# An attention and feed-forward kernel: another way to the condition vector, and another order of the work inside an attention step

### Which function is being tuned?

```python
x = rotate(x, condB_theta, condB_phi)                 # per group of 4 features, sines and cosines of two angles
emb = silu(sin_emb(timestep)) @ W_ada + b_ada         # [512] @ [512, 1024]
scale, shift = split(emb, 2)
x = layer_norm(x) * (1.0 + scale) + shift
q, k, v = x @ Wq + bq, x @ Wk + bk, x @ Wv + bv       # 16 heads of 32
scores = where(mask, -inf, q @ k.T / sqrt(32) + attention_bias)
ctx = softmax(scores) @ v
x = x + (ctx @ Wo + bo)
x = x + gelu2(layer_norm(x) * g2 + beta2) @ W1 ... @ W2
...                                                    # adapter with an expert, layer norm, a stencil; S = D = 512, F = 2048
```

### Which lines change?

- The condition: ScalarE scales tiles 0 and 2 of W_ada by their silu columns into `ada_sums`, VectorE adds tiles 1 and 3 scaled in the same way, and TensorE sums over the partitions with a column of ones: 16 products in place of 32, and behind the turns of x in place of ahead of them.
- The opening: ScalarE does the sine, silu and rotation ahead of rounding the first parts of Wq and Wk, which are now loaded behind x on the SyncE queue; VectorE and GpSimd take the low parts later; the warm-up products are 46, 0, 4, 8, 4, 0 in place of 24, 2, 2, 6, 2, 2.
- The rows of the condition are spread ahead of step 0, through the two banks of the turns, in place of steps 3 and 4.
- A step: TensorE sums context and spreads behind the second turn, and no longer has jobs behind the first; jobs of queries, keys and values are no longer halved. VectorE takes all four maxima before it copies the turned head 1; ScalarE copies turned heads 2 and 3 behind the four exponents.

```diff
-WARM_UP = (24, 2, 2, 6, 2, 2)
+WARM_UP = (46, 0, 4, 8, 4, 0)
-V_AT = ((0, 0),), ((0, 1),), ((1, 0), (1, 1)), ((1, 2), (1, 3))
+V_AT = ((0, 1),), ((0, 2),), ((1, 1),), ((1, 2),)
-QK_AT = {1: (((2, 0), (2, 1)), ((2, 3), (3, 0))), 2: (((5, 0), (5, 1)), ((6, 0), (6, 2))), 3: (((8, 0), (8, 1)), ((9, 0), (9, 1)))}
+QK_AT = {1: ((2, 1), (3, 1)), 2: ((5, 1), (6, 1)), 3: ((8, 1), (9, 1))}
-OA_AT = (((7, 1), (10, 0), (10, 3), (11, 1)), ((12, 0), (12, 3), (13, 2), (14, 1)))
+OA_AT = (((7, 1), (10, 1), (11, 1), (12, 1)), ((12, 3), (13, 1), (14, 1), (14, 3)))
...
             @block.sync
+                for which, (out, name) in enumerate(((raw_q, "wq"), (raw_k, "wk"))):
+                    sp.dma_start(out[:, 0, :], a[name][:, 0, :]).then_inc(first_in[which], 16)
                 for k in range(DT):
                     sp.dma_start(w_ada[:, k, :], a["L1_cond_W_ada"][k * P:(k + 1) * P]).then_inc(ada_in[k], 16)
...
             @block.vector
+                for i in range(2):
+                    k = HX * i + 1
+                    dve.wait_ge(ada_in[k], 16)
+                    dve.wait_ge(ada_scaled, i + 1)
+                    v.scalar_tensor_tensor(ada_sums[:, i, :], w_ada[:, k, :], silu[:, k:k + 1], ada_sums[:, i, :], ALU.mult,
+                                           ALU.add).then_inc(ada_summed, 1)
...
                         bias_and_max(s, i)
-                        if i == 1 and s:
-                            take_turned(s - 1, 1)
-                        if i == 2 and s:
-                            invert(s - 1)
                         if i == GH - 1:
+                            if s:
+                                invert(s - 1)
                             spoil(s)
-                            if s >= 2:
-                                take_ctx(s - 2)
+                            if s:
+                                take_turned(s - 1, 1)
                         others(s, i)
+                    if s >= 2:
+                        take_ctx(s - 2)
...
             @block.scalar
-                for which, (out, name) in enumerate(((raw_q, "wq"), (raw_k, "wk"))):
-                    act.dma_start(out[:, 0, :], a[name][:, 0, :]).then_inc(first_in[which], 16)
...
                 for t in range(T):
+                    if t in (0, HX):
+                        act.wait_ge(waved, 3)
+                        act.wait_ge(ada_in[t], 16)
+                        nc.scalar.activation(ada_sums[:, t // HX, :], w_ada[:, t, :], ACT.Identity, scale=silu[:, t:t + 1]).then_inc(ada_scaled, 1)
...
                         exponent(s, i)
-                        if s and i < GH - 1:
-                            take_turned(s - 1, (0, 2, 3)[i])
-                        if i == GH - 1 and s >= 2:
+                        if s and i == 0:
+                            take_turned(s - 1, 0)
+                        if i == 1 and s >= 2:
                             copy_recip(s - 2)
...
+                        if s == 0 and i < 2:
+                            copy_row(i)
+                    if s:
+                        for head in (2, 3):
+                            take_turned(s - 1, head)
...
             @block.tensor
-                pe.wait_ge(waved, 3)
-                for k in range(DT):
-                    pe.wait_ge(ada_in[k], 16)
-                    for m in range(2 * DT):
-                        last = nc.tensor.matmul(ps_cond[:, m:m + 1], w_ada[:, k, m * P:(m + 1) * P], silu[:, k:k + 1],
-                                                start=(k == 0 and m == 0), stop=(k == DT - 1 and m == 2 * DT - 1))
-                last.then_inc(cond_summed, 1)
                 for j in range(T):
                     keep_warm(WARM_UP[1 + j])
...
                 keep_warm(WARM_UP[-1])
+                pe.wait_ge(shared.ident_made, 5)
+                for i in range(2):
+                    pe.wait_ge(ada_summed, i + 1)
+                    for m in range(2 * DT):
+                        last = nc.tensor.matmul(ps_cond[:, m:m + 1], ada_sums[:, i, m * P:(m + 1) * P], ones[:, :],
+                                                start=(i == 0 and m == 0), stop=(i == 1 and m == 2 * DT - 1))
+                last.then_inc(cond_summed, 1)
...
+                for n in range(2):
+                    cond_row(n)
                 for s in range(STEPS):
                     scores(s)
-                    if s >= 2:
-                        context(s - 2)
-                        spread(s - 2)
                     for i in range(GH):
                         if s:
                             turn(s - 1, i)
-                        jobs(s, i)
+                        if i == 1 and s >= 2:
+                            context(s - 2)
+                            spread(s - 2)
+                        if i:
+                            jobs(s, i)
```

More of the change, by code:

```diff
@@ L96 @@
 JOB_V = (2, 3, 4, 5)
[L97 to L100, removed]
+JOB_QK = {1: 6, 2: 8, 3: 11}
+JOB_OA = ((10, 13, 14, 15), (16, 17, 18, 19))
+JOB_O, JOB_H = range(20, 24), range(24, 28)
 OUTPUT_GROUPS = [range(GROUPS // 2), range(GROUPS // 2, GROUPS - 1), range(GROUPS - 1, GROUPS)]
 EARLY_STAGES = len(OUTPUT_GROUPS) - 1
-V_AT = ((0, 0),), ((0, 1),), ((1, 0), (1, 1)), ((1, 2), (1, 3))
+V_AT = ((0, 1),), ((0, 2),), ((1, 1),), ((1, 2),)
 V_TAKEN = ((0, 3), (1, -1), (1, 3), (2, -1))
 WEIGHTS_ROUNDED_AT, Q_SPLIT_AT = ((1, 0), (1, 2)), (1, 3)
-QK_AT = {1: (((2, 0), (2, 1)), ((2, 3), (3, 0))), 2: (((5, 0), (5, 1)), ((6, 0), (6, 2))), 3: (((8, 0), (8, 1)), ((9, 0), (9, 1)))}
-QK_ROUNDED = {1: ((2, 2), (3, 1)), 2: ((5, 2), (6, 3)), 3: ((8, 2), (9, 2))}
-QK_TAKEN = {1: ((2, 3), (3, 2)), 2: ((5, 3), (7, -1)), 3: ((8, 3), (9, 3))}
-ROWS_AT, ROWS_TAKEN = ((3, 3), (4, 1)), ((4, 0), (4, 2))
-OA_AT = (((7, 1), (10, 0), (10, 3), (11, 1)), ((12, 0), (12, 3), (13, 2), (14, 1)))
-OA_TAKEN = (((7, 3), (10, 2), (11, 0), (11, 3)), ((12, 2), (13, 1), (13, 3), (14, 3)))
+QK_AT = {1: ((2, 1), (3, 1)), 2: ((5, 1), (6, 1)), 3: ((8, 1), (9, 1))}
+QK_TAKEN = {g: tuple((s, 3) for s, _ in QK_AT[g]) for g in QK_AT}
+OA_AT = (((7, 1), (10, 1), (11, 1), (12, 1)), ((12, 3), (13, 1), (14, 1), (14, 3)))
+OA_TAKEN = (((7, 3), (10, 3), (11, 3), (12, 3)), ((13, -1), (13, 3), (14, 3), (15, -1)))
 O_FIRST_AT = (STEPS - 1, 1)
 W1_ROUND_AT = (((5, 0), (6, -1), (6, 0), (6, 2)), ((9, 0), (9, 2), (10, 0), (10, 2)),
-               ((11, 1), (11, 3), (12, 0), (12, 2)), ((13, 0), (13, 2), (14, 0), (14, 2)))
-W1_SPLIT_AT = {0: (9, 10), 1: ((9, 1), (10, -1), (10, 1), (10, 3)), 2: ((11, 2), (12, -1), (12, 1), (12, 3))}
+               ((11, 1), (11, 2), (12, 0), (12, 2)), ((13, 0), (13, 2), (14, 0), (14, 2)))
+W1_SPLIT_AT = {0: (9, 10), 1: ((9, 1), (10, -1), (10, 1), (11, -1)), 2: ((12, -1), (12, 1), (12, 2), (13, -1))}
 MASKS_FROM, POOL_HEADS = 2, (0, 1)
-BO_AT = 5
+BO_AT = 2
 def job_q(g):
@@ L242, in attention @@
         full = probs[:, SLOTS_FULL:SLOTS_FULL + DT, :]
+        ada_sums = full.rearrange("p a b -> p (a b)").rearrange("p (i n) -> p i n", i=2)
         normed, divisors = [probs[:, j, :] for j in range(T)], [probs[:, T + j, 0:P] for j in range(T)]
@@ L270, in attention @@
         shift_made, residual_chain, residual_made = sem("shift_made"), sem("residual_chain"), sem("residual_made")
+        rows_filled, rows_copied = sem("rows_filled"), sem("rows_copied")
         mask_made, bias_masked = sem("mask_made"), sem("bias_masked")
@@ L380, in _ @@
                 g_.memset(minus[:, :], -1.0).then_inc(shared.ident_made, 1)
+                g_.memset(ones[:, :], 1.0).then_inc(shared.ident_made, 1)
                 def inverse_deviation(n):
@@ L412, in residual @@
                     g_.tensor_tensor(x1[:, t, :], x1[:, t, :], cond_rows[:, 1, :], ALU.add).then_inc(residual_made, 1)
-                pool.wait_ge(shared.ident_made, 4)
+                pool.wait_ge(shared.ident_made, 5)
+                for t in range(T):
+                    inverse_deviation(t)
                 pool.wait_ge(first_rounded, 2)
                 g_.tensor_tensor(wk[1][:, 0, :], raw_k[:, 0, :], wk[0][:, 0, :].bitcast(F32), ALU.subtract).then_inc(first_split_k, 1)
-                for t in range(T):
-                    inverse_deviation(t)
                 pool.wait_ge(x_hi, 1)
@@ L493, in _ @@
                         v.bn_aggr(moments[:, t, :], stats[:, t, :]).then_inc(stats_made, 1)
+                for i in range(2):
[4 more added lines that the diff above has]
+                                           ALU.add).then_inc(ada_summed, 1)
+                dve.wait_ge(first_rounded, 1)
+                v.scalar_tensor_tensor(wq[1][:, 0, :], raw_q[:, 0, :], DH ** -0.5, wq[0][:, 0, :].bitcast(F32),
+                                       ALU.mult, ALU.subtract).then_inc(first_split_q, 1)
                 dve.wait_ge(cond_summed, 1)
@@ L721, in copy_row @@
                 def copy_row(n):
-                    act.wait_ge(job_filled, JOB_ROWS[n] + 1)
-                    nc.scalar.copy(cond_rows[:, n, :], job_bank(JOB_ROWS[n])[:, :]).then_inc(job_taken, 1)
```

(41 more changed lines are left out.)

8 lines of the change are left out of this document (3 added, 5 removed).

### What did one profiled run look like?

One profiled execution on the slowest core, in us unless ns is written; L12 is line 12 of the kernel. 1 busy time (PEld: TensorE's weight loads), 2 busy tenths in 40 slices (PEclk: granted clock), 3 DMA queues, 4 the chain that ended last, 5 costly groups with the idle time before them and its releaser, 6 DMA issues. The chain is left out here.

```text
span 327.9 us, 5483 instructions; the slowest of 8 cores (320.6 to 327.9 us)
## 1 busy us (share of the span) xinstructions
PE 282.7 (86%) x2062; PEld 214.0 (65%) x2062; DVE 207.5 (63%) x461; ACT 153.7 (47%) x304; POOL 98.3 (30%) x108
## 2 busy tenths in 40 slices
PE   8499989939777887779778859999999999899894
PEld 8399657726565655555445538988888887687531
DVE  3350664471657867665777859268878379594784
ACT  2450665462674665644556743366646412312222
POOL 1160120490049995232003103000000001754751
PEclk9755999987999999989799999999999999999999
DMA  7999993560554743318203000088421700000004
GB/s 113 324 289 314 326 340 127 141 244 2 184 202 100 265 154 127 92 42 297 90 9 121 2 0 2 9 263 289 151 71 56 284 6 0 33 2 33 27 7 128
DMA packets 14185, 43.16 MB, mean 132 GB/s; under 512 B 1336, under 2 KB 1860, under 8 KB 11856
## 3 DMA queue, kind: packets, MB, share of 16 engines
q1 hardware_dynamic: 13872, 42.30, 39.4%
q10 hardware_dynamic: 288, 0.52, 1.1%
HBM read 41.75 MB, written 1.05 MB: 130 GB/s over the span
## 5 line engine op out<-in xcount | busy, mean ns | idle before, releaser
L698 ACT ACTIVATE at_probs<-at_probs,at_neg_max 128x512 f32<-128x512 f32 x64 | 46.4, 725 | 43.6 <-DVE at_neg_max L553 43.4
L1038 PE MATMUL shared<-h_hi,weights 128*128 128x512 f32 (+1 forms) x152 | 41.9, 360 | 0.3 <-PEq L327 0.3
L1537 PE MATMUL ff_acc<-weights,ff_act_hi 128*128 128x512 f32 x128 | 42.0, 409 | 0.0
L553 DVE CUSTOM_DVE_ANT_0 at_probs<-shared,at_probs 128x512 f32<-128x512 f32 x48 | 32.2, 684 | 12.7 <-PE shared L867 5.3
L882 PE MATMUL at_ps_p<-padded,at_probs 128*128 128x128 f32 x256 | 36.5, 278 | 2.8 <-ACT at_probs_t L708 1.5
L398 POOL TENSOR_TENSOR at_probs<-at_probs,at_masked_add 128x512 f32<-128x512 f32 x28 | 32.0, 1174 | 21.1 <-DMA at_probs<-in_fside_Bx16xSxS 21.1
L882 PEld LDWEIGHTS at_ps_p<-padded,at_probs 128*128 128x128 f32 x256 | 29.4, 142 | 13.5 <-issue 9.2
L708 ACT COPY at_probs_t<-at_ps_p 128x512 f32<-128x512 f32 x47 | 27.3, 581 | 21.8 <-PE at_ps_p L882 21.5
L828 PE MATMUL at_ps_m<-weights 128*128 128x512 f32 x108 | 31.4, 423 | 4.8 <-DVE at_q_lo L523 4.0
L1038 PEld LDWEIGHTS shared<-h_hi,weights 128*128 128x128 f32 x152 | 27.0, 188 | 5.0 <-issue 0.5
L1537 PEld LDWEIGHTS ff_acc<-weights,ff_act_hi 128*128 128x128 f32 x128 | 23.4, 189 | 6.0 <-issue 1.4
(11 more groups left out here) (252 smaller groups left out, 583.7 us busy)
## 6 DMA issues: line engine op xcount, KB each, us to landing
at_probs<-in_fside_Bx16xSxS SPq DMA_DIRECT2D x16, 1024.0 KB, 6.3
raw<-in_L_cond_W SPq DMA_DIRECT2D x4, 1024.0 KB, 7.5
at_w_ada<-in_L_cond_W_ada SPq DMA_DIRECT2D x4, 512.0 KB, 12.0
at_raw_b<-in_L_cond_W SPq DMA_DIRECT2D x2, 1024.0 KB, 8.8
ff_raw<-in_L_cond_W SPq DMA_DIRECT2D x2, 1024.0 KB, 6.8
at_probs<-in_x SPq DMA_DIRECT2D x2, 512.0 KB, 10.4
at_probs_t<-in_L_cond_Wv SPq DMA_DIRECT2D x1, 1024.0 KB, 17.2
at_rows<-in_attention_rows SPq DMA_DIRECT2D x1, 1024.0 KB, 19.3
```

Source lines behind the costliest of these rows:

```text
L553: v.tensor_tensor_reduce(tile_of(s, head), ps_s[head][:, :], tile_of(s, head), -1.0, 3.0e38, ALU.add, ALU.min, neg_max[s % 2][:, head:head ...
L698: nc.scalar.activation(tile_of(s, head), tile_of(s, head), ACT.Exp, scale=-1.0, bias=neg_max[s % 2][:, head:head + 1], accum_out=sums[s % ...
L1038: last = nc.tensor.matmul(shared.banks[i % SCORE_BANKS][:, tokens], lhs, rhs, start=(k == 0 and tokens.start == 0), stop=(k == len(pairs) ...
L1537: last = nc.tensor.matmul(acc[n % 2][:, :], lhs, rhs, start=(i == 0 and k == 0), stop=(i == FT - 1 and k == 2))
```

### How fast was the old version?

| | us |
|---|---|
| three timed runs | 348.11, 335.55, 332.0 |
| median | 335.55 |
| the profiled execution's own time | 329.78 |
| its span, slowest core (cores 320.6 to 327.9) | 327.9 |
| PE busy | 282.7 (86%) |
| DVE busy | 207.5 (63%) |
| ACT busy | 153.7 (47%) |
| POOL busy | 98.3 (30%) |
| DMA moved | 43.16 MB, mean 132 GB/s |

### What was predicted before the run?

It took an opening chain ending in xt, and 16 steps where TensorE is busiest but idle about a fifth of the time, as the bounds: 6 + 11 = 17 us off 334 us gives 317 us, between 306 and 327.

### What happened to the run time?

Change in run time: -8.4%.

The changed kernel took 305.81 us (median of 4 runs, 304.72 to 306.78). The ratio is 0.9161, with a 95% interval of 0.9061 to 0.9262, so the change made the kernel 8.4% faster. Applied to the 335.55 us of before, the ratio gives 307.4 us.

What follows compares the result with a forecast made beforehand.

Steps and rivals of the forecast that it cites:

- The opening, 6 us from a shorter condition behind the turns: Opening: half the condition's passes, placed behind the turns of x, start xt 4 to 7.5 us earlier, say 6.
- The range for xt: End of the opening: xt starts at 27.5 to 31 us in place of 35.18, last normalised tile at 22 to 23.
- nothing behind xt would get longer: Behind the opening: no stretch after xt takes longer, so the gain of about 6 us is kept.
- The steps, 11 of 19.4 us of TensorE's waits: The 16 steps: of TensorE's 19.4 us of waits for maxima, context bank and low queries, 11 are counted as gained.
- the maxima stand behind VectorE's copy of turned head 1: Steps: TensorE waits 8.7 us for maxima queued behind that VectorE copy; the new order takes the maxima first.
- The context bank gets the length of two turns to come free: Head of a step: TensorE waits 6.7 us for this bank; the new order gives it two turns' time.
- The low queries, 4.0 us: Steps: TensorE waits 4.0 us for the low queries, part of the 19.4 us of waits.
- The rest returns as waits for turned banks: Steps: what is not gained of 19.4 us returns as waits for turned banks, copied later, and for VectorE in the last steps.
- Slower, 345 us, by late copies of turned heads: Late copies hold each of 15 steps by 1.5 us, 22 us; low clock eats the opening's 6 us; chance 0.03 slower.

### Why the forecast had the direction right and the size too small

The forecast was 17 us off, 6 in the opening and 11 in the steps, for 317 us, between 306 and 327; the kernel gained 28 us (333.7 to 305.8), at the very edge of that range.

**The main cause.** ScalarE's order inside an attention step. With that order alone put back, the changed kernel took 330.95 us in place of 305.81, as much as 25 of the gained 28 us. In the old order ScalarE copied turned heads 2 and 3 between its four exponents and the spread reciprocals behind the last. Those turns stand behind whole jobs on TensorE, so ScalarE waited for them (21.5 us in the kernel before, 7.2 us in the changed one), its later exponents slipped, the reciprocals came late (VectorE waited 15.9 us for them), and so the context was taken late and the next scores and context on TensorE too. Now the reciprocals are copied behind the second exponent, and turned heads 2 and 3 behind the fourth. No run separates these two moves; that the late reciprocals were the link is read from the traces.

The gain is not ScalarE's alone. Given to the kernel before by itself, its new order brought a ratio of 0.9887, some 3 us, and VectorE then waited 34.4 us for turned head 1 in place of 21.1. In the changed kernel that wait is 3.1 us, and three things work on it: no job between turns 0 and 1 on TensorE, context and spread behind turn 1, and VectorE's copy behind its maxima. Each put back alone left the wait at 3.1 to 4.1 us on the cores read, and the time at 311.19, 307.19 and 302.12 us: the first costs some 5 us, the other two nothing that is clear of the uncertainty. So ScalarE's order needs company, and the three stand in for one another. That is a reading of single runs: no run kept ScalarE's new order and put back two of the three. New places of the jobs with all the old orders of a step lost even the 5 us of the opening (332.64 us, against 327.68 with the new opening and the whole old step).

The Trainium skill, "PSUM — Partial Sum Buffer", section "Engine vs sequencer instructions", says that the queues of ScalarE, VectorE and GpSimd are strictly first in, first out, and that matrix products start and complete in program order. The traces agree: in the kernel with ScalarE's old order put back, reciprocals that were ready at 97.8 us were copied at 104.09 us, behind two copies that waited for turns.

**Step by step.**

- *The opening, 6 us from a shorter condition behind the turns.* Right in size. The new opening with the old steps took 327.68 us, a ratio of 0.9842, 5.3 us. With only sine, rotation and loads in the new order the time stayed within its uncertainty (ratio 0.9983), xt starting at 34.54 us, so the gain comes with the new condition and its place behind the turns; how much of it is the halved number of products, how much their place and how much the warm-up was not separated. The range for xt (the scaled and shifted x), 27.5 to 31 us, was a little late: it started at 24.9 to 30.0 us on the eight cores, because the last normalised tile was ready at 19.8 to 22.7 us and not at 22 to 23, x having landed earlier than the trace of before could tell. There ScalarE waited for the weights until 11.52 us; in the changed kernel the rotation began at 5.86 us. That nothing behind xt would get longer did not hold: from xt to the first scores it took 9.2 us before and takes 10.6 us on the mean core. On the slowest cores TensorE's clock in that stretch was 1.00 before and is 0.70 now, and the first products of queries and keys take 0.63 us each in place of 0.40; the rows of the condition stand there too, but with only the new opening, where they do not, it was already 10.2 us.
- *The steps, 11 of 19.4 us of TensorE's waits.* The direction was right and the size too small. From the first scores of step 0 to those of step 15 the mean core went from 136.0 to 120.2 us, and what is behind from 146.4 to 143.8: 18.4 us. TensorE's idle time in the steps fell by 11.6 us (24.7 to 13.1), close to the 11, but by luck, as two errors cancel: with one load of W1 moved ahead (see the waits for turned banks below) it was 7.7 us, so 17.0 us of waits could go, and 5.4 came back through a load that the sum did not have. What else the sum left out is TensorE's busy time, 4.2 us less in the steps, 2.3 of it moved ahead of step 0, and the 2.6 us behind the steps, which go away again with ScalarE's old order (146.3 us).
- *Why the steps gain: the maxima stand behind VectorE's copy of turned head 1.* This step failed. With VectorE's old order alone put back the kernel took 302.12 us, a ratio of 0.9074 (0.9013 to 0.9135), no loss at all. In the new step turn 1 comes right behind turn 0, so VectorE finds it early wherever its copy stands: it waited 3.8 us for turned heads there, and 21.1 us in the kernel before. The waits for maxima and context bank were the right waits to name, but the engine named as their releaser was only the last of a chain, and what held the chain was ScalarE's order. The prediction counted ScalarE's later copies of turned heads as a cost only.
- *The context bank gets the length of two turns to come free.* True, and worth little by itself: with the context back ahead of turn 0 the kernel took 307.19 us, an interval that meets that of the changed one.
- *The low queries, 4.0 us.* The wait went, but not by the place of the keys' products alone. In step 2 of the kernel before, their first half waited for the bank that VectorE emptied late in the same step. That step took 15.6 us and takes 8.3 now; with the old places of TensorE's jobs alone put back it took 10.1 us and the wait was 0.2 us. So the places carry 1.8 of these 7.3 us and the other orders the rest. All of the places together carry about 5 us (311.19 us with them put back).
- *The rest returns as waits for turned banks.* TensorE did wait 13.3 us for a turned head, which looks like it. But 9.3 us of that are one wait with another cause. In step 11 VectorE waits for the third quarter of W1 (the first weights of the feed-forward part). Its load stands in SyncE's program behind the load of the bias of step 15, which waits until TensorE's turns within step 10 have freed a slot; everything behind VectorE waits too:

```profile
120.16 0.51 PE L877 MATMUL shared<-at_k_hi,at_q_hi 32*128 32x512 f32 x3
...
120.63 0.43 SPq L345 DMA_DIRECT2D raw<-in_L_cond_W  x1
...
132.39 0.43 DVE L601 CAST weights<-raw 128x512 fp32r<-128x512 f32 x1 [9.89 <-DMA raw<-in_L_cond_W]
...
135.47 1.09 PE L894 MATMUL at_ps_p<-padded,at_probs 128*128 128x128 f32 x4 [9.34 <-DVE at_probs_t L571]
...
136.49 0.80 PE L877 MATMUL shared<-at_k_hi,at_q_hi 32*128 32x512 f32 x3
```

The same places in the kernel before, where the wait is 1.5 us:

```profile
146.66 0.43 SPq L345 DMA_DIRECT2D raw<-in_L_cond_W  x1
...
149.95 0.50 PE L867 MATMUL shared<-at_k_hi,at_q_hi 32*128 32x512 f32 x3
...
155.91 0.43 DVE L593 CAST weights<-raw 128x512 fp32r<-128x512 f32 x1 [1.47 <-DMA raw<-in_L_cond_W]
```

There the load was issued 3.3 us ahead of the scores of step 11, because a job stood behind the last turn of step 10 and was itself held up; now that turn is TensorE's last work of step 10, and the load is issued 0.5 us behind those scores. VectorE wanted it 7.8 us after its issue before (155.91 - 1.47 against 146.66), and wants it 1.9 us after now; it took 9.2 and 11.8 us to arrive. Shorter steps alone do not explain it: with ScalarE's old order put back, step 10 took 10.4 us on the mean core in place of 7.1, and the same wait was still 4.2 to 8.9 us. With that load moved ahead of the last bias the kernel took 296.96 us, 8.8 us less: that much of the steps' gain was given back in the changed kernel.

- *Slower, 345 us, by late copies of turned heads.* It did not happen. From 80 to 120 us TensorE was busy 38.64 of 40 us, and such waits other than the one above make 4 us in all. The 345 us did not follow from its own terms either: 334 us less 19.4 of waits and with 22 us of new ones is 337 us.

### What carries over to other kernels?

When the waits of the busiest engine name one releaser, follow it one engine further before the gain is sized: look in each in-order engine for work that is ready and stands behind a wait for something later, as the reciprocals did on ScalarE. Orders of several engines that depend on each other should be changed and taken away together as well as singly, since here one alone gave 3 us and all together 18, and a change that costs nothing to take away may be standing in for another. When work moves within a step, check which loads are released by it and were just in time: one load in the wrong place of a queue took back 8.8 us.

### What did the runs show of the hardware?

In the kernel with only the new opening, the condition's 32 passes took 3.63 us on three of its cores and 6.82 us on another, from the same instructions. On that slow core TensorE had sat idle for 4.06 us ahead of the turns of the third tile, and its clock then stood at 0.50, the lower of its two levels (1.2 of 2.4 GHz). Its timeline, and its busy time by stretch (length, PE, PEld, DVE, ACT, POOL, clock, DMA share, GB/s):

```profile
22.49 0.55 PE L981 MATMUL shared<-padded,x 128*128 128x128 f32 x3 [4.06 <-ACT x L758]
...
24.86 6.82 PE L988 MATMUL at_ps_p<-at_ones,at_probs 128*128 128x1 f32 x32
```

```profile
24.80:31.80 7.00, 6.88 (x34) 6.79 (x32) 0.08 (x1) 0.00 (x0) 0.00 (x0) 0.50 0.99 265
```

In the changed kernel, on its slowest core, the same wait was 0.97 us, the stretch ran at 1.00, and the passes took 3.63 us. On the slow core the lower clock cost 3.2 us on top of the wait itself. The length of the wait alone does not tell what the passes get: with the old places of the jobs one core waited 4.19 us ahead of the third tile, ran at 0.76 from 18 to 25 us, and its passes, from 25.07 us on, stood at 1.00 and took 3.63 us, while another core, whose longest wait between the turns was 2.43 us, ran them at 0.50 in 6.82 us. Warm-up products of a fixed number between the turns do not give the passes the same clock on every core. The Trainium skill, "TensorE: Matmul & The Clock Gate", section "What's actually happening", says that a gate in front of the array passes a share of the clock's pulses, set by how busy TensorE was. The two durations here agree with its two levels, 6.82 against 3.63 us being a factor of 1.9.
